# Causal attention makes three rows at its head, the last batch's statistics come half by half from PSUM, and GpSimd's root begins with the variance

**Profile.** The page is one execution under the profiler, slowest core; times in us unless marked ns, Lnnn a source line. Parts: engine busy times, 40 slices in busy tenths (PEclk is TensorE's granted clock), DMA queues, the critical chain, the costliest instruction groups (busy, mean ns, idle before and its releaser), DMA issues.

```text
span 820.9 us, 12472 instructions
## 1 busy us (share of the span) xinstructions
PE 766.6 (93%) x3854; PEld 598.6 (73%) x3854; DVE 639.0 (78%) x1669; ACT 580.6 (71%) x1212; POOL 239.9 (29%) x735
## 2 busy tenths in 40 slices
PE   6999999899999999999859999989999988999996
PEld 5788887667888999788636666656777366888874
DVE  5888785788788888878789999876885756878773
ACT  4555553897776676665679999975675847787862
POOL 5654530000000000004075655245770023333410
PEclk9999999999999999999989999999999999999999
DMA  8600000000000000000000000001000000111011
GB/s 234 152 1 1 1 1 0 1 1 0 1 1 1 1 1 1 0 1 1 0 1 1 2 1 1 1 2 51 1 2 1 0 1 1 33 34 40 27 40 39
DMA packets 21467, 13.92 MB, mean 17 GB/s; under 512 B 749, under 2 KB 19866, under 8 KB 21402
## 3 DMA queue, kind: packets, MB, share of 16 engines
q1 hardware_dynamic: 21402, 13.13, 5.6%
HBM read 8.94 MB, written 4.19 MB: 16 GB/s over the span
## 4 chain that ended last, share of the span: by engine, by line
PE 60%; ACT 16%; DVE 14%; issue 7%; POOL 2%; DMA 0%; DVEq 0%; ACTq 0%; POOLq 0%
PE bank L298 11%; PE bank L300 10%; PE bank L299 10%; PE bank L718 9%; ACT scratch_f L933 5%; PE bank L808 4%; PE bank L672 3%; PE bank L668 3%; PE bank L669 3%; DVE x_stream L1417 2%; PE bank L528 2%; ACT scratch_f L291 2%; ACT scratch_f L1005 2%; PE bank L736 2%; ACT scratch_f L1022 2%
## 5 line engine op out<-in xcount | busy, mean ns | idle before, releaser
L933 ACT ACTIVATE scratch_f<-bank,lstm_bias 128x512 f32<-128x512 f32 (+1 forms) x252 | 145.2, 638 | 23.8 <-PE bank L672 16.6
L265 POOL TENSOR_TENSOR ln_diff<-ln_stats 128x4 f32<-128x4 f32 x64 | 16.2, 253 | 408.1 <-DVE ln_stats L254 408.1
L291 ACT ACTIVATE scratch_f<-x_stream,ln_bias,ln_rstd 128x128 f32<-128x128 f32 x256 | 104.7, 483 | 17.0 <-POOL ln_bias L283 17.0
L718 PE MATMUL bank<-scratch_f 128*128 128x512 f32 (+3 forms) x256 | 95.8, 517 | 4.2 <-DVE scratch_f L1401 4.2
L298 PE MATMUL bank<-col_hi,scratch_r 128*128 128x512 f32 (+1 forms) x252 | 93.6, 371 | 4.3 <-ACT scratch_f L933 3.3
L300 PE MATMUL bank<-col_hi,scratch_r 128*128 128x512 f32 (+1 forms) x252 | 92.8, 368 | 0.0
L299 PE MATMUL bank<-col_lo,scratch_r 128*128 128x512 f32 (+1 forms) x252 | 92.8, 368 | 0.0
L298 PE MATMUL bank<-adjT_hi,scratch_r 128*128 128x512 f32 x192 | 78.9, 411 | 3.6 <-DVE col_lo L1271 2.2
L1005 ACT ACTIVATE scratch_f<-scratch_f,soft_bias 128x512 f32<-128x512 f32 (+3 forms) x128 | 80.6, 632 | 0.5 <-DVE soft_bias L1600 0.5
L718 PEld LDWEIGHTS bank<-scratch_f 128*128 128x128 f32 x256 | 46.2, 189 | 43.7 <-issue 36.8
L299 PE MATMUL bank<-adjT_lo,scratch_r 128*128 128x512 f32 x192 | 75.9, 395 | 0.0
(11 more groups left out here) (201 smaller groups left out, 1909.4 us busy)
## 6 DMA issues: line engine op xcount, KB each, us to landing
x_stream<-in_x SPq DMA_DIRECT2D x16, 256.0 KB, 5.3
out_x<-x_stream SPq DMA_DIRECT2D x16, 256.0 KB, 2.3
adj_rows<-in_adj SPq DMA_DIRECT2D x2, 1024.0 KB, 5.6
scratch_f<-in_L_gnn_Whh SPq DMA_DIRECT2D x1, 768.0 KB, 10.1
scratch_f<-in_L_gnn_W SPq DMA_DIRECT2D x2, 128.0 KB, 2.3
scratch_f<-in_L_gnn_Wqkv SPq DMA_DIRECT2D x1, 192.0 KB, 2.6
scratch_f<-in_L_gnn_Wg SPq DMA_DIRECT2D x2, 64.0 KB, 5.3
gat_w<-in_L_gnn_W SPq DMA_DIRECT2D x1, 64.0 KB, 2.0
```

Source lines behind the costliest of these rows:

```text
L291: i = act.activation(N[:, st.ring(lag, ring), c, :], X[:, bass.ds(b, 1), c, :].rearrange("p o d -> p (o d)"), ACT.Relu, bias=nbias[:, r, c ...
L718: mm = pe.matmul(bank[7][:, t0:T], N[:, r, c, :], PT[:, c, t0:T], start=(c == 0), stop=(c == CH - 1))
L933: i = act.activation(tile_view(TG[:, k, g, :], p), tile_view(bank[4 * k + g], p), ACT.Tanh, bias=lstm_bias[:, p - 1, g:g + 1], scale=1.0 i ...
```

**Starting point.**

| | us |
|---|---|
| median of three runs (823.01 to 825.34) | 823.79 |
| profiled execution, as timed | 822.69 |
| its span in the profile | 820.9 |
| PE busy | 766.6 (93%) |
| DVE busy | 639.0 (78%) |
| ACT busy | 580.6 (71%) |
| GpSimd busy | 239.9 (29%) |

**Task.**

```python
h = jnp.maximum(_layernorm(x, axis=-1), 0.0)
x = x + _L2_gnn_ref(h, adj, ...)
h = jnp.maximum(_layernorm(x, axis=-1), 0.0)
x = x + _L3_gnn_ref(h, adj, Wqkv, Wo)

# _L2: agg = einsum('nm,bmd->bnd', A_hat, features)
#      h = relu(_batchnorm(agg.reshape(-1, d) @ W1.T + b1, g1, be1))
#      out = _batchnorm(h @ W2.T + b2, g2, be2)
# _L3: scores = q @ k.T * scale + adj_mask, causal; y = softmax(scores) @ v; y @ Wo
```

**Change tried.**

1. Seam 1: the two halves of batch 15 are read by DVE from PSUM, half 0 first, as soon as its product is there (`last_z`), and half 0 is aggregated before half 1 is read. ACT copies half 1 first and half 0 after DVE has read it. Half 1 is read by DVE after ACT's copy of it.
2. `bn_params`: the variance signals GpSimd itself, where now the second operation behind it does. The two operations on the mean follow while GpSimd makes the root. This holds at both seams.
3. Seam 2: the copy of batch 15 to `o_kept` moves behind `bn_params`; the wait of PE for all copies moves from the loop's start to the first product with N.
4. Head of the attention: columns, transposes, residuals and statistics of batches 0, 1 and 2 stand ahead of the loop on ACT, PE and DVE. Rows 1 and 2 no longer belong to steps 1 and 2, and ACT normalises row 1 ahead of the high part of batch 0's queries. Step 1 is written out; the loop begins at step 2 (3 on ACT).
5. Padding: 28 becomes 19 at seam 1, 17 becomes 14 before the attention, 19 becomes 14 and stands behind the transposes of row 2.

```diff
@@ PE @@
-            keep_busy(28, 7)
+            keep_busy(19, 7)
...
-            keep_busy(17, 5)
+            keep_busy(14, 5)
             pe.wait_ge(att["w_split"], 1)
-            pe.wait_ge(l2_kept, NB)
-            pipeline(pe, 8, 4, 4, att_step)
+            for b in range(ATT_ROWS):
+                back_to_rows(Step(b, b), att)
+            keep_busy(14, 5)
+            rows_to_col(Step(1, 1), att, 3)
+            keep_busy(4, 5)
+            queries(Step(1, 1))
+            pipeline(pe, 8, 4, 4, att_step, first=2)
@@ ACT @@
-                    for h in range(HALVES):
+                    for h in range(HALVES) if b < NB - 1 else (1, 0):
+                        if b == NB - 1 and h == 0:
+                            act.wait_ge(last_stats, 1)
                         i = act.activation(z_kept(h, b), bank[2 + 2 * r + h][:, :], ACT.Copy)
...
             act.wait_ge(bn_ready, 2)
-            pipeline(act, 8, 4, 5, att_step)
+            for b in range(ATT_ROWS):
+                column(Step(b, b))
+            ln_apply(act, Step(0, 0), 0, 3, 4)
+            rows_high(Step(2, 2))
+            ln_apply(act, Step(1, 1), 0, 3, 4)
+            queries_high(Step(2, 2))
+            pipeline(act, 8, 4, 5, att_step, first=3)
@@ DVE @@
+                    if b == NB - 1:
+                        dve.wait_ge(last_z, 1)
+                        dve.bn_stats(bst1[:, 0, b, :], bank[2 + 2 * r][:, :]).then_inc(last_stats, 1)
+                        dve.wait_ge(last_stats, 1)
+                        dve.wait_ge(l2_zstats, b)
+                        then(dve.bn_aggr(bmv[:, 0, :], bst1[:, 0, :, :].rearrange("p b s -> p (b s)")))
+                        dve.wait_ge(last_copied, 1)
+                        dve.bn_stats(bst1[:, 1, b, :], bank[3 + 2 * r][:, :]).then_inc(l2_zstats, 1)
+                        return
...
-                then(dve.tensor_scalar(bve[:, w], bmv[:, w, 1], 1.0, EPS, ALU.mult, ALU.add))
+                dve.tensor_scalar(bve[:, w], bmv[:, w, 1], 1.0, EPS, ALU.mult, ALU.add).then_inc(bn_var, 1)
                 then(dve.tensor_tensor(bmb[:, w], bmv[:, w, 0], bias, ALU.add))
-                dve.tensor_tensor(bsh[:, w], bias, bmb[:, w], ALU.subtract).then_inc(bn_var, 1)
-                dve.wait_ge(bn_var, k)
+                then(dve.tensor_tensor(bsh[:, w], bias, bmb[:, w], ALU.subtract))
                 dve.wait_ge(bn_rs, k)
...
-                dve.tensor_copy(o_kept(b), bank[6 + r][:, :]).then_inc(l2_kept, 1)
+                if b < NB - 1:
+                    dve.tensor_copy(o_kept(b), bank[6 + r][:, :]).then_inc(l2_kept, 1)
...
+            dve.tensor_copy(o_kept(NB - 1), bank[7][:, :]).then_inc(l2_kept, 1)
...
-            pipeline(dve, 8, 4, 4, att_step)
+            for b in range(ATT_ROWS):
+                rows(Step(b, b))
+                dve.wait_ge(att["x_new"], b + 1)
+                ln_stats(dve, Step(b, b), 0, 3)
+            rows_low(Step(1, 1))
+            queries_low(Step(1, 1))
+            pipeline(dve, 8, 4, 4, att_step, first=2)
```

More of the change, by code:

```diff
@@ L28 @@
 AHEAD = 2
+ATT_ROWS = 3
 EPS = 1e-5
@@ L844, in att_step @@
                 if st.has(1):
[L845 to L851 removed]
+                    queries(st)
                 if st.has(3):
@@ L1090, in att_step @@
             def att_step(st):
-                if st.has(0):
-                    b = st.b(0)
-                    if st.from_(0, 1):
-                        act.wait_ge(att["t1"], b)
-                    act.activation(HT, o_kept(b), ACT.Identity, bias=bbi[:, 2:3], scale=bsc[:, 2:3]).then_inc(att["col"], 1)
+                if st.has(0) and st.from_(0, ATT_ROWS):
+                    column(st)
                 if st.has(4):
@@ L1119, in att_step, with column, rows_high, queries_high @@
                     ln_apply(act, st, 1, 3, 4)
+            def column(st):
+                b = st.b(0)
+                if st.from_(0, 1):
+                    act.wait_ge(att["t1"], b)
+                act.activation(HT, o_kept(b), ACT.Identity, bias=bbi[:, 2:3], scale=bsc[:, 2:3]).then_inc(att["col"], 1)
+            def rows_high(st):
+                b, r = st.b(2), st.ring(2, 2)
+                act.wait_ge(att["t2"], b + 1)
+                if st.from_(2, 2):
+                    act.wait_ge(att["sc"], 4 * b - 4)
+                act.activation(NTh[:, r, :], bank[1][:, :], ACT.Copy).then_inc(att["nt_hi"], 1)
+            def queries_high(st):
+                b, r = st.b(2), st.ring(2, 2)
+                act.wait_ge(att["proj"], b + 1)
+                act.activation(QTh[:, r, :], bank[2][:, :], ACT.Copy).then_inc(att["qt_hi"], 1)
             act.wait_ge(l2_o_stats, NB)
@@ L1567, in u_row @@
                                              ALU.add, ALU.max, top[:, c:c + 1]).then_inc(att["u"], 1)
-                def low(dst, bk, high):
-                    return dve.tensor_tensor(dst, bank[bk][:, :], high.bitcast(F32), ALU.subtract)
-                if st.has(0):
-                    b = st.b(0)
-                    dve.wait_ge(att["t1"], b + 1)
-                    dve.tensor_tensor(xb(b), bank[0][:, :], xb(b), ALU.add).then_inc(att["x_new"], 1)
+                if st.has(0) and st.from_(0, ATT_ROWS):
+                    rows(st)
                 if st.has(2):
```

61 lines of the change are left out of this document (34 added, 27 removed).

**Estimate beforehand.** TensorE was taken to bound the kernel nearly everywhere except at two seams. From the profiled 822.69 us, 0.22 + 0.39 + 0.85 + 2.10 - 0.2 - 1.05 - 1.0 = 1.3 came off, giving 821.4; range 818.8 to 824.2.

**After the run.** New time over old: 0.9964, so close to no change.

The changed kernel took **822.48 us** (median of 20 executions, 819.24 to 825.64) beside 824.47 for the kernel before in the same session (20 executions, 822.57 to 827.47). The ratio is **0.9964, 95% interval 0.9951 to 0.9977**. On 824.47 that is 3.0 us less, 1.9 to 4.0; the plain difference of the medians is 2.0. By the prediction's bound of 0.3% the middle of the interval lies just on the side of faster, and the interval reaches to both sides of the line.

What follows compares the result with a forecast made beforehand.

Steps and rivals of the forecast that it cites:

- seam 1, statistics: Seam 1: batch 15's statistics, read straight from PSUM, end at 630.06 instead of 630.28; gain 0.22 us.
- root, seam 1: Seam 1: GpSimd's root starts 0.25 us behind the variance's start instead of 0.64; gain 0.39 us.
- seam 2, copy and root: Seam 2: aggregate no longer waits for batch 15's copy (0.46) and root begins with the variance (0.39); gain 0.85 us.
- three rows, against the rows of before: Attention's head: three rows ahead of the loop bring batch 2's scores earlier at full clock; gain 2.10 us.
- GpSimd beside DVE: Both seams: second operation on the mean may end behind GpSimd's root; loss 0.1 us each, 0.2 in all.
- first dip: Attention's head: clock falls to 1.2 GHz on the 14 padding products; loss 1.05 us (0 to 3.1).
- second dip: Attention's head: clock falls on batch 0's scores 2 and 3 and batch 1's queries; loss 1.0 us (0 to 1.3).
- 27.5 to 28 us from the last product to the scores of batch 2: Sign for the head: batch 2's scores come 27.5 to 28 us after the last l2 product, previously 30.5.
- The clock holds at the head: Rival, attention's head: no clock loss there, or padding hides its dip; 819.3 us, chance 0.25.
- Seam 1 dips too: Rival, seam 1: the clock also falls there behind the longer pause; 822.9 us, chance 0.15.
- The padding itself on the path: Rival, attention's head: 14 paddings at half clock hold the first transposes 3.1 us late; 824.9 us, chance 0.12.
- Head without effect: Rival, attention's head: first rounds wait for the exponentials anyway, so the 2.10 goes; 822.4 us, chance 0.10.

Runs made afterwards that it cites:

- e3: Changed kernel with more padding matmuls in TensorE's pauses at the attention's head (16, 3, 3, 14, 5 and 5); 819.90 us, ratio 0.9927.
- e7: Changed kernel with added padding matmuls at the start of the second block's attention; 821.68 us, ratio 0.9950.
- e11: Changed kernel run again with no edit; 820.61 us, ratio 0.9940.
- e4: Changed kernel with 6 instead of 14 padding products behind the third group of transposes; 821.73 us, ratio 0.9948.
- e2: Changed kernel with both seams put back, so only the attention's head is new; 826.40 us, ratio 0.9999.
- e10: Changed kernel with 28 instead of 19 padding products at seam 1; 822.25 us, ratio 0.9959.
- e5: Kernel before, order and seams untouched, with more padding at the attention's head; 825.08 us, ratio 1.0006.
- e8: e3 with added padding matmuls at the start of the second block's attention; 820.46 us, ratio 0.9948.
- e1: Kernel before with the change's two seams alone (padding 28 to 19 and 17 to 14), attention's head as before; 823.03 us, ratio 0.9964.
- e9: e3 with 28 instead of 19 padding products at seam 1; 820.60 us, ratio 0.9940.
- e12: e9 run again with no edit; 820.30 us, ratio 0.9940.

**Why the prediction came out as it did.**

**The sum, term by term,** against the profiles:

| term | predicted gain | measured | by |
|---|---|---|---|
| seam 1, statistics | 0.22 | 0.34 | after |
| root, seam 1 | 0.39 | 0.39 | after |
| seam 2, copy and root | 0.85 | 0.85 | after |
| three rows, against the rows of before | 2.10 | 2.15 | e3 (26.75 - 24.60) |
| GpSimd beside DVE | -0.20 | 0 | after |
| first dip | -1.05 | -0.86 | e7 against e3 |
| second dip | -1.00 | -1.12 | after against e7 |
| end of the last batch | 0 | 0.28 | after |
| sum | 1.3 | 2.0 | |

**What was right.** The two roots and seam 2 came out to the hundredth: they are chains of DVE and GpSimd operations with nothing beside them, and the chain after is the chain before with one link taken out. The head's 2.10 for a full clock, followed through ACT, PE and DVE to the third scores, is 2.15. Both dips came where the forecast put them, and each cost what it was charged, within 0.2. That both came is in part luck: the second profile of the changed kernel (e11) has them at the same places, but e4 and e7 have the first alone, e2 a single long one, and e10 the second at another place. The second dip was put on scores 2 and 3 of batch 0 and the queries of batch 1, and in the changed kernel it lies there. That the loop carries a gain at its entrance to the end is shown by the 127.3 against 127.6.

**What was wrong.** Two small terms. The statistics at seam 1 were counted at 0.59 and 0.70 with four handovers of 0.04, from a start at 627.36 behind the statistics of batch 14. Set back by the 4.94, they started at 632.22 - 4.94 = 627.28: neighbours on DVE overlap there too (631.01 + 1.29 is 632.30). That is 0.08 of the miss. From there to the variance it took 634.91 - 632.22 = 2.69, where 2.73 had been counted with the variance's own handover: the other 0.04. The other is the 0.2 for GpSimd beside DVE. The step said that bn_shift, with two SBUF inputs, may end behind the root; it ran from 635.17 for 0.19 (0.16 before) inside a root that ran from 635.16 to 635.86, and the scale follows the root by 0.10 as before. The rule cited from the Trainium skill ("SBUF — State Buffer", section "Who interferes with whom"), by which the later of the two waits the other out, would have put bn_shift behind 635.86. It didn't wait at either seam, nor did the root become longer (0.70 and 0.55, as before). For pairs of 128x2 and 128x1 operands the measurement decides against the charge; what made the 0.65 of the earlier trace rows stays untested. Besides these two, the 0.28 at the end of the last batch stood in no term. And one sign was put wrongly: 27.5 to 28 us from the last product to the scores of batch 2 is the sum without its two dips. With them it is 29.5, and 696.53 - 667.12 = 29.41 came, counted from the last statistics.

**What was right in size and wrong in name** is the 2.10. The prediction called it the worth of three rows, and set it against rows of before that had two dips in them already. e5 takes these out: 0.84 of the 2.15 is the old head's own clock, and 1.31 is the new order. The new head pays 1.98 for its dips, more than its order gains: 1.31 + 0.84 - 1.98 = 0.17 is left. The forecast's sum held it because it used the same rows for both; read as a statement on the order, it is 0.8 too high. e2 says the same in time: 0.9999.

**The rivals.** *The clock holds at the head* did not come by itself; e3 makes it come, at 2.0 below the changed kernel in the rows. *Seam 1 dips too* did not come in the profile of the changed kernel; e8 has it, at 1.70, the upper bound that the prediction gave. *The padding itself on the path* is what e2's profile shows in part (2.06 late, bound 3.1), yet with 26.57 at the third scores and no longer time than before: its mechanism is real, its total was too high, because a long dip takes the place of the second one. *Head without effect* is what e2 measures, for a reason other than the one it gave: the third round does run behind three exponentials on ACT, as the prediction's own path had it, yet at full clock the new order comes 1.31 earlier (24.60 against 25.91); the clock takes the gain.

**The time.** The forecast was 821.4 and the median is 822.48, inside the range. The gain was put at 1.3 against the profiled run; the ratio says 3.0 (1.9 to 4.0), and the rows 2.0. Two errors met and partly cancelled: the sum was too low by 0.7, and the profiled run of before (822.69), on which it was made, was 1.8 below the median that 20 executions gave. Together they give 821.4 - 0.7 + 1.8 = 822.5, the median that came; that the forecast lay only 1.1 from it is luck. The 1.0 between rows and ratio is within the interval. e1 has the same gap (its rows give 0.73 + 0.85 at the seams, 0.38 behind the third scores and 0.15 lost ahead of them, 1.8 in sum, and its ratio 3.0, from 1.7 to 4.3), and there the granted clocks of whole executions account for most of it. e1's twelve have a mean of 0.9887, the 27 of before 0.9854, and a straight line through those 27 falls by 0.42 us per 0.001 of the clock. By that estimate 1.4 of e1's 3.0 goes with the clock, and 1.6 is left, about what its rows give. Whether the new seams keep the clock up or chance did isn't shown, and for the kernel before in the session of the changed kernel there are no such clocks, so its 1.0 stays open.

**What to carry to other kernels.**

Where a kernel narrows to a chain of small operations, take links out of the chain and let the last needed value signal by itself: here such gains came out within 0.12 us of their sums and survived to the end. Before crediting a new order with time at a place where TensorE pauses, run the old order there with its pauses filled as well: otherwise the clock of the one is compared with the order of the other. By the rows here, padding that keeps the clock up is worth placing inside the pauses between groups, short enough to end before the next real work; in one block in front of that work it delays it as soon as the clock is low.

**What the runs showed of the hardware.**

TensorE's clock falls behind short pauses too. At 417.30 it had fallen behind a stretch with little PE work, four matmuls with a pause of 2.28 us in front of them; the window of the kernel before ahead of that fall:

```profile
413.90:417.30 3.40, 0.66 (x4) 0.42 (x4) 3.40 (x18) 1.33 (x2) 3.09 (x10) 1.00 0.00 0
```

At the head of the changed kernel it went to 0.50 behind PE busy 1.44 of 3.50 us, where no pause was longer than 0.94. With those pauses filled by three small matmuls each, and some more around them, it stayed at 1.00 (e3, e8, e9, e12). The Trainium skill, page "TensorE: Matmul & The Clock Gate", section "A second HAM failure mode: psum-queue depth-cycling", tells of a kernel in which short idle times between groups of matmuls make the clock go back and forth between its two levels; these traces agree. And the same instructions do not always get the same clock: behind the 2.45 us pause at seam 1 it held in six profiles and fell in one.

The scatter of 5 to 6 us between executions of one kernel goes with the granted clock of the whole run: of the changed kernel's 20, the fastest four (819.24 to 819.59) all read 0.993, and the slowest three (825.24 to 825.64) all 0.982. The profiles show three places of it: the start of the kernel, where ACT's copy in the first block moves by 2.5 us; the second block behind 409 us, where the clock stood low for between 7 and 21 us and the stage differs by 3.2; and the attention's head, where the third scores came between 24.60 and 27.71. The first two lie ahead of the change and together are larger than it. What a low clock costs does not follow from its length alone: 20.5 us of it in the second block went with a loss of 3.1 beside 7 us of it, 3.4 us on padding at the head cost nothing (e4), and 3.7 us at seam 1 cost 1.70 (e8). A profile of one execution must be read stage by stage, or a different start, or a different clock 200 us ahead of the change, is taken for the change.
